# A two-layer decoder block on one core: work of one half placed inside the attention steps and tiles of the other

## The chip, the cores and the metric

The kernel runs on one core of a Trainium2 chip. The metric is device time in microseconds. Five engines with queues of their own work side by side: PE (matrix products; PEld is its weight load), DVE (vector operations), ACT (activation functions and scaled copies), POOL (vector operations and indirect DMAs) and SP (DMAs only). Each engine takes its instructions in the order in which they were issued; between engines there are only semaphores. In PSUM, where PE writes, the program names eight banks.

## The reference

The input `x` is 16 batches of 128 tokens by 128 channels, `ctx_768` 16 batches of 128 by 96. Each sublayer adds its result to x and normalizes (layer norm):

1. layer 0 attention: causal, 16 heads of 8 channels, softmax;
2. layer 0 "cross attention": the cosine of every projected token against every projected context row, 128 by 128 per batch, as it stands;
3. layer 0 experts: 8 experts (128 to 256 to 128, relu). The first expert of a token is its best logit's; its output, halved, is added to the token, and that goes to the second expert. The two outputs are weighed by their softmax values and summed; an inner layer norm with gamma and beta follows, then the outer one;
4. layer 1 attention: causal, 16 heads (a window of 128 on 128 tokens);
5. layer 1 cross attention: queries from x, keys and values from the context, 16 heads;
6. layer 1 experts: 16 experts, the best three of each token, weights normalized to 1.

## The kernel before

**Attention.** `attention_pe`, `attention_act`, `attention_dve` and `attention_pool` each run over steps i; a step has four groups g of four heads. In step i an engine works on batch i (scores, maximum, exp), still on batches i - 1 to i - 3 (transposed probabilities, values, output projection, sum and norm), and already on i + 1 (projections). The object `first` covers batches 0 to 15 of sublayer 1; `later` covers steps 16 to 47: sublayers 4 (to 31) and 5. `sequences` issues the steps, two in each turn of a hardware loop and the ends unrolled. Scores alternate between banks 0 and 1, transposed probabilities use 2 and 3, values write bank 4 or 5 by the parity of the batch, projections bank 6, outputs bank 7. fp32 probabilities are split into a rounded high part (`probsT_hi`, ACT, L643) and a rest (`probsT_lo`, DVE, L708).

**Cosine, routing of layer 0.** When `first` is done, `cosine_front_pe` and its fellows project tokens and context of eight batches, form dots and squared norms, scale, add x and normalize; then `route0_*` compute the logits, pick two experts per token by chained DVE operations (`pick`, L934), count the tokens before each one by matmuls with a triangular matrix (`prefix`) and give each token a slot in the memory of its expert's tiles (`placed`). `send_pool` (L1122) scatters the tokens by one indirect DMA per batch. Half 0 (batches 0 to 7) goes first, then half 1.

**Tiles.** `tiles_pe`, `tiles_act`, `tiles_dve`, `tiles_sp` work off tiles of 128 slots of one expert: SP loads four tiles (a quad), PE transposes them (L1150), two matmuls up (L1157), relu on ACT (L1196), two down (L1165), the bias on DVE. In a round that boosts (round 0 of layer 0), POOL scatters each result to the slot of the second expert (`back_pool`, L1248); in the others SP stores a quad. Layer 0 has four runs of 15 tiles, in the order: round 0 of half 0, round 0 of half 1, round 1 of half 0, round 1 of half 1. Round 1 of a half can load only when all of its round 0 is scattered. Layer 1 has two runs of 39 tiles.

**Combinations.** `fetch0_pool` and `fetch1_pool` gather each token's results by indirect DMA; `combine0_*` and `combine1_*` weigh, sum and normalize four batches at a time, after all tiles.

The order of the calls in the queues is that of the functions at the end of the file (L1463 to L1612). For DVE:

```python
            attention_dve(dve, first)
            for r in routes0:
                cosine_dve(dve, gates0, 2 * r.part)
                route0_dve(dve, r)
            tiles_dve(dve, moe0)
            for r in routes0:
                for g in range(2):
                    combine0_dve(dve, fusing, r, g)
            attention_dve(dve, later)
            for r in routes1:
                route1_dve(dve, r)
            tiles_dve(dve, moe1)
```

Of the kernel before, what the change touches and what calls it, by code (L numbers as in the profile page):

```python
# [6 lines left out]
B, T, C, H = 16, 128, 128, 16  # L7
# [5 lines left out]
GB = 4  # L13
# [9 lines left out]
PACK = 2 * FH + 2 + C  # L23
ROUND = 8388608.0
# [24 lines left out]
def decoder(nc, a, out, scratch):  # L49
    ctx = ExitStack()  # L50
    with ctx:
# [10 lines left out]
        ctx_all = sb("ctx_all", [128, B * CTX])  # L62
        ident = sb("ident", [128, 128])
        causal = sb("causal", [128, 128])
        ident_r = sb("ident_r", [128, 128], F32R)
        causal_r = sb("causal_r", [128, 128], F32R)
        sel = sb("sel", [128, 2, UN])
# [3 lines left out]
        sum_halves = sb("sum_halves", [128, 128])  # L71
        minus_half = sb("minus_half", [128, GB, 2])
        ln_eps = sb("ln_eps", [128, GB])
        zero_col = sb("zero_col", [128, 1])
        zero_row = sb("zero_row", [128, 128])

        w_qkv = sb("w_qkv", [128, 3 * C])
        bq0 = sb("bq0", [128, 1])
        bk0 = sb("bk0", [128, 1])
        bv0 = sb("bv0", [128, C])  # L80
        w_out0 = sb("w_out0", [128, C])
        bo0 = sb("bo0", [128, C])

        raw = sb("raw", [128, 8, 128])
        wT = sb("wT", [128, 8, 128])
        wv_cos = sb("wv_cos", [128, 128])
        wt_cos = sb("wt_cos", [CTX, 128])
        bvx = sb("bvx", [128, 1])
        btx = sb("btx", [128, 1])

        wqx = sb("wqx", [128, C])
        wkx = sb("wkx", [CTX, C])
        wvx = sb("wvx", [CTX, C])
        wox = sb("wox", [128, C])
        bq1 = sb("bq1", [128, 1])
        bk1 = sb("bk1", [128, 1])
        bv1 = sb("bv1", [128, C])
        bo1 = sb("bo1", [128, C])

        gate_w0 = sb("gate_w0", [128, E0])  # L100
        gate_b0 = sb("gate_b0", [128, E0])
        gate_w1 = sb("gate_w1", [128, E1])
        gamma = sb("gamma", [128, C])
        beta = sb("beta", [128, C])

        pack0 = sb("pack0", [128, E0, PACK])
        pack1 = sb("pack1", [128, E1, PACK])
        rank0 = sb("rank0", [128, E0])
        rank1 = sb("rank1", [128, E1])


        xs = sb("xs", [128, 2, C])
        cs = sb("cs", [128, 2, CTX])
        xT = sb("xT", [128, 2, 128])
        cT = sb("cT", [CTX, 2, 128])
# [22 lines left out]

        xgT = qg[:].rearrange("p h b c -> p h (b c)")
        x1T = sb("x1T", [128, 2, GB * 128])
        cgT = kj[0:CTX].rearrange("p h b c -> p h (b c)")
        yg = sb("yg", [128, 2, GB, C])

# [1526 lines left out]
```

## Time and profile before

| | |
|---|---|
| device time, median of 3 runs | 923.19 us (921.42 to 924.81) |
| device time of the profiled execution | 920.5 us |
| its span, first to last instruction | 918.5 us |
| granted clock of TensorE, mean | 0.870 |
| PE busy | 680.6 us (74%) |
| PEld busy | 533.8 us (58%) |
| DVE busy | 597.5 us (65%) |
| ACT busy | 586.6 us (64%) |
| POOL busy | 327.6 us (36%) |

Busy time is what an engine spends in instructions; "idle before" is its time without one ahead of a group, with what ended most of it. A granted clock of 1.00 is full speed, 2.4 GHz; 0.50 is 1.2 GHz. The shares are averages over stretches that differ a lot, so the stretches are read one by one further below.

### The profile page before, as it was taken

What the parts mean: (1) busy time and instruction counts of PE and PEld (TensorE: products, weight loads), DVE (VectorE), ACT (ScalarE), POOL (GpSimd) and SP (SyncE); (2) the same over time, 40 slices, a digit from 0 to 9 for tenths busy, and PEclk for the clock granted to TensorE, in tenths of its full rate; (3) what the DMA queues carried; (4) which work ended last, traced back from release to release, by engine and by line L of the source; (5) the groups of instructions that cost most, each with busy time, mean ns of one, the idle gap of its engine ahead of it and who ended that gap; (6) DMA issues with size and microseconds to landing.
All of it is one profiled execution on the core that took longest, in us unless ns stands there. A gap on an engine that the chain in (4) does not pass through costs nothing.

```text
span 918.5 us, 17359 instructions
## 1 busy us (share of the span) xinstructions
PE 680.6 (74%) x4196; PEld 533.8 (58%) x4196; DVE 597.5 (65%) x1700; ACT 586.6 (64%) x2394; POOL 327.6 (36%) x634
## 2 busy tenths in 40 slices
PE   6999999755687910079999999999998208999200
PEld 4777777534577810057777777777776208888200
DVE  5889888364564531348888888999995723555403
ACT  4999999541354631259999999999995005666301
POOL 1132222216563335322323223233331377145473
PEclk9999999987799965579999999999998558999655
DMA  5997000002143501000000000000000014455211
GB/s 146 286 336 234 0 0 1 1 1 59 53 145 108 142 23 46 0 1 1 1 0 0 0 1 1 1 1 0 0 1 1 22 54 142 122 142 145 64 51 31
DMA packets 57455, 54.33 MB, mean 59 GB/s; under 512 B 8384, under 2 KB 52720, under 8 KB 57008
## 3 DMA queue, kind: packets, MB, share of 16 engines
q1 hardware_dynamic: 50880, 39.92, 15.1%
q0 software_dynamic: 5792, 13.41, 4.7%
q8 instruction: 26, 0.43, 0.2%
q10 hardware_dynamic: 720, 0.27, 0.1%
q14 instruction: 37, 0.30, 0.1%
HBM read 37.29 MB, written 27.89 MB: 71 GB/s over the span
## 4 chain that ended last, share of the span: by engine, by line
PE 26%; ACT 11%; DVE 6%; POOL 6%; issue 5%; DVEq 1%; DMA 1%; ACTq 0%; POOLq 0%
ACT probs L672 6%; PE bank L524 6%; PE bank L1157 4%; PE bank L1165 3%; PE bank L531 3%; PE bank L546 3%; POOL slot_x L1127 3%; POOL w_raw L1394 2%; ACT probsT_hi L643 2%; PE bank L522 2%; DVE neg_max L702 1%; ACT o_raw L661 1%; PE bank L1150 1%; DVE qg L730 1%; ACT probs L1196 1%
## 5 line engine op out<-in xcount | busy, mean ns | idle before, releaser
L672 ACT ACTIVATE probs<-bank,neg_max 128x128 f32<-128x128 f32 x768 | 272.5, 375 | 26.3 <-DVE neg_max L702 22.6
L524 PE MATMUL bank<-kj,qg 128*128 128x512 f32 x384 | 199.4, 601 | 0.0
L672 ACT ACTIVATION_READ_ACCUMULATOR probs<-bank,neg_max 128x1 f32 x768 | 164.0, 213 | 0.0
L702 DVE TENSOR_REDUCE neg_max<-bank 128x4 f32<-128x512 f32 x192 | 132.0, 687 | 34.2 <-PE bank L524 27.9
L708 DVE TENSOR_TENSOR probsT_lo<-bank,probsT_hi 128x512 fp32r<-128x512 f32 x192 | 132.2, 689 | 20.2 <-ACT probsT_hi L643 17.9
L782 POOL TENSOR_TENSOR v_pad<-v_f,zero_row 128x64 fp32r<-128x64 f32 x96 | 28.9, 322 | 281.7 <-DVE v_f L739 275.5
L531 PE MATMUL bank<-ident,probs 128*128 128x128 f32 x768 | 119.0, 277 | 4.9 <-ACT probs L672 4.1
L1196 ACT ACTIVATE probs<-bank,probs 128x128 f32<-128x128 f32 x276 | 86.0, 364 | 53.8 <-PE bank L1157 53.8
L643 ACT ACTIVATE probsT_hi<-bank 128x512 fp32r<-128x512 f32 x192 | 118.4, 617 | 0.5 <-PE bank L531 0.5
L546 PE MATMUL bank<-probsT_hi,v_pad 128*128 128x256 f32 x384 | 109.5, 366 | 0.0
L1157 PE MATMUL bank<-x1T,probs 128*128 128x128 f32 x552 | 90.4, 289 | 10.1 <-DVE probs L1214 7.4
L531 PEld LDWEIGHTS bank<-ident,probs 128*128 128x128 f32 x768 | 85.6, 141 | 19.2 <-ACT probs L672 16.5
L1165 PE MATMUL bank<-pack,probs 128*128 x552 | 92.0, 290 | 0.7 <-ACT probs L1196 0.7
L1127 POOL DMA_INDIRECT slot_x<-x_all,r_slot_i x64 | 63.1, 987 | 61.9 <-DVE r_slot_i L1016 25.1
L1157 PEld LDWEIGHTS bank<-x1T,probs 128*128 128x128 f32 x552 | 75.5, 199 | 16.8 <-issue 11.6
L546 PEld LDWEIGHTS bank<-probsT_hi,v_pad 128*128 128x128 f32 x384 | 62.5, 191 | 34.1 <-issue 33.9
L1232 DVE TENSOR_TENSOR eo<-bank,pack 128x128 f32<-128x128 f32 x108 | 31.5, 291 | 77.0 <-PE bank L1165 76.2
L1165 PEld LDWEIGHTS bank<-pack,probs 128*128 128x128 f32 x552 | 73.8, 194 | 8.1 <-issue 1.6
L546 PE MATMUL bank<-probsT_lo,v_pad 128*128 128x256 f32 x384 | 77.0, 282 | 0.9 <-DVE probsT_lo L708 0.8
L524 PEld LDWEIGHTS bank<-kj,qg 128*128 128x128 f32 x384 | 69.3, 194 | 5.7
L568 PE MATMUL bank<-ident,xs 128*128 128x128 f32 x48 | 13.7, 286 | 73.1 <-ACT x_all L1334 67.8
L522 PE MATMUL bank<-causal_r,ident_r 128*128 128x512 f32 x128 | 62.6, 489 | 4.0 <-DVE kj L735 4.0
(217 smaller groups left out, 1191.1 us busy)
## 6 DMA issues: line engine op xcount, KB each, us to landing
slot_x<-in_zeros SPq DMA_DIRECT2D x2, 2560.0 KB, 27.6
xq<-slot_x SPq DMA_DIRECT2D x18, 256.0 KB, 3.3
slot_y<-eo SPq DMA_DIRECT2D x18, 256.0 KB, 2.4
slot_x<-in_empty SPq DMA_DIRECT2D x2, 1056.0 KB, 17.0
pack<-in_L_ffn_W SPq DMA_DIRECT2D x1, 2048.0 KB, 12.9
xq<-slot_x SPq DMA_DIRECT2D x6, 264.0 KB, 3.6
xq<-slot_b SPq DMA_DIRECT2D x6, 256.0 KB, 3.3
slot_b<-eo SPq DMA_DIRECT2D x6, 256.0 KB, 2.6
```

The source lines that it names most:

```text
L522: nc.tensor.matmul(bank[slot(g, 2)][:], ident_r[:], causal_r[:].unsqueeze(1).broadcast_to([128, HU, 128]), start=True, stop=False)
L524: nc.tensor.matmul(bank[slot(g, 2)][:], qg[:, par, g, :], kj[:, par].rearrange("p a b -> p (a b)"), start=not layer.causal, stop=True).the ...
L531: last = nc.tensor.transpose(bank[2 + slot(g, 2)][:, j * 128:(j + 1) * 128], probs[:, g, j, :], ident[:])
L546: last = nc.tensor.matmul(bank[4 + par][:, half * 256:(half + 1) * 256], v_pad[:, par, half, 128 * w:128 * w + 128], part[:, slot(g, 2), 2 ...
L643: nc.scalar.activation(probsT_hi[:, slot(g2, 2)].rearrange("p a b -> p (a b)"), bank[2 + slot(g2, 2)][:], ACT.Copy).then_inc(p.probsT, 1)
L672: ins = nc.scalar.activation(probs[:, g, j, :], bank[slot(g, 2)][:, j * 128:(j + 1) * 128], ACT.Exp, bias=neg_max[:, g, j:j + 1], accum_ou ...
L702: nc.vector.reduce_max(neg_max[:, g, :], sc, AX, negate=True).then_inc(p.max, 1)
L708: nc.vector.tensor_tensor(probsT_lo[:, slot(g2, 2)].rearrange("p a b -> p (a b)"), bank[2 + slot(g2, 2)][:], probsT_hi[:, slot(g2, 2)].rea ...
L1127: nc.gpsimd.indirect_dma_start(r.rows, bass.IndirectOffsetOnAxis(ap=r.slot_i[:, k, b:b + 1], axis=0), x_all[:, bass.ds((r.part * PB + b) * ...
L1157: last = nc.tensor.matmul(bank[2 + t % 2][:, cols(c)], wq_buf[:, t % 4, cols(c)], xqT[:, f % 2, j, :], start=True, stop=True)
L1165: last = nc.tensor.matmul(bank[4 + t % 2][:, 0:C], hidT[:, t % 2, c, :], packed[:, bass.ds(at + (FH + c * C), C)], start=(c == 0), stop=(c ...
L1196: ins = nc.scalar.activation(hidT[:, t % 2, c, :], bank[2 + t % 2][:, cols(c)], ACT.Relu, bias=wq_buf[:, t % 4, FH + c:FH + c + 1])
```

## The change

- **Loops.** Attention is unrolled fully (`p.steps()` in place of `sequences`), since each step now issues different things.
- **Inputs.** Weights and context come already transposed and packed side by side: ten loads and those of the tokens in place of some fifty. The weight transposes on PE are gone, and so are the context's transposes and copies in the cross layer. The packed experts of layer 1 are loaded into the same memory as those of layer 0, after all tiles of layer 0. PE waits for all constants before its first instruction.
- **Cosine inside `first`.** Three matmuls of 512 columns per four batches (`cosine_item_pe`, at g 0, into bank 4 or 5) prepare the projected context, its product with the weights, and a row of 1/norms spread over the partitions. Then, per batch, at g 2 of steps 3, 4, 6 and 7 after its own: a transpose of x, two matmuls of 192 columns (dots and the projected token, whose square ACT sums), a transpose of the normalized result, the logits. They write the bank that values of this batch will use; ACT copies them to `stage` at g 3, and values waits for it. `first` runs to step 22.
- **Routing of layer 0.** Picks of half 0 in step 15, its slots in step 16, its sends at the end of POOL's steps 16 (three), 17 (three) and 18 (two). Picks of half 1 between tiles 2 to 12, its slots ahead of tile 15's sums.
- **Order of the tiles of layer 0:** round 0 and round 1 of half 0, then round 0 and round 1 of half 1.
- **Combinations of layer 0:** half 0's between tiles of the last round, half 1's in steps 17 to 22 of the later attention.
- **Layer 1:** a transpose and the logits per batch inside the cross layer's steps; picks of half 0 in step 44, slots in 45 and 46, eight sends after each of POOL's steps 45 to 47; routing of half 1 between tiles 1 to 16, its 24 sends when its slots are placed; the combination of half 0 between tiles of half 1 (ACT at tiles 57 and 68, DVE at 60 and 71).
- In a tile, the two copies of weights and bias are one of 258 columns.

The core of the diff:

```diff
-        moe0 = Moe("m0", pack0, E0, [Run(routes0[part], NT0, 0, True) for part in range(PARTS)]
-                   + [Run(routes0[part], NT0, 1, False) for part in range(PARTS)])
+        moe0 = Moe("m0", E0, [Run(routes0[0], NT0, 0, True), Run(routes0[0], NT0, 1, False),
+                              Run(routes0[1], NT0, 0, True), Run(routes0[1], NT0, 1, False)])
...
                 if g == 0:
                     pe.wait_ge(p.v_parts, 2 * i + 2)
                     need(pe, p.o_raw, i - 1)
+                    if p.tail.now(i):
+                        pe.wait_ge(p.tail.kept, p.tail.done(i))
...
+            if kind == 0:
+                last = nc.tensor.matmul(into[0:XH, :], wt_aug[0:CTX + 1], ctx_T[:, bass.ts(q, GB * 128)],
+                                        start=True, stop=True)
+            elif kind == 1:
+                pe.wait_ge(c.item_kept, c.items(i - 1))
+                last = nc.tensor.matmul(into[:], wv_nat[0:XH], tI[:, GB * q:GB * (q + 1), 0:128], start=True, stop=True)
+            else:
+                pe.wait_ge(c.diag, q + 1)
+                last = nc.tensor.matmul(into[:], ones[:], diag.rearrange("p a b -> p (a b)"), start=True, stop=True)
...
+        def cosine_pe(pe, p, i, par):
...
+            if c.has(i, 4):
+                nc.tensor.matmul(into[:, DOTS_AT:DOTS_AT + GW], kept[:, 0:128], gw[:, b, :], start=True, stop=False)
+                last = nc.tensor.matmul(into[:, DOTS_AT:DOTS_AT + GW], bv_cols[0:XH], tI[:, b, :], start=False, stop=True)
+            if c.has(i, 7):
+                last = nc.tensor.matmul(into[:, LOGITS_AT:LOGITS_AT + E0], kept[:, X1_AT:X1_AT + 128], gate_w0,
+                                        start=True, stop=True)
+            if c.norms_at(i) is not None:
+                for b in range(GB):
+                    last = nc.tensor.matmul(into[:, NORMS_AT + b:NORMS_AT + b + 1], sqT[:, bass.ts(b, 128)],
+                                            ones[0:XH, 0:1], start=True, stop=True)
+            if c.has(i, 6):
+                pe.wait_ge(c.x1, i - 5)
+                last = nc.tensor.transpose(into[:, X1_AT:X1_AT + 128], batch(i - 6), ident)
+            if c.has(i, 3):
+                pe.wait_ge(p.x, i - 2)
+                last = nc.tensor.transpose(into[:, 0:128], batch(i - 3), ident)
+            last.then_inc(c.turned, 1)
...
+        def cosine_act(act, p, i, par):
...
+            ins = nc.scalar.activation(stage[:, par, lo:hi], made[:, lo:hi], ACT.Copy)
+            if c.has(i, 4):
+                ins = nc.scalar.activation(junk[:], made[:, V_AT:V_AT + XH], ACT.Square, accum_out=n2[:, par, :])
+            ins.then_inc(c.kept, 1)
...
+        def cosine_pool(pool, p, i):
...
+            if c.has(i - 1, 4):
+                nc.gpsimd.tensor_tensor(rv[:, par, :], n2[:, par, :], norm_floor[:, 0:1], ALU.add).then_inc(c.rv, 1)
+                nc.gpsimd.tensor_tensor(rv[:, par, :], rv[:, par, :], minus_half[:, 0:1], ALU.pow).then_inc(c.rv, 1)
+                nc.gpsimd.tensor_tensor(cosw[:, par, :], R_all[:, bass.ts(b, 128)], rv[:, par, :].broadcast_to([128, C]),
+                                        ALU.mult).then_inc(c.weights, 1)
...
+                pool.wait_ge(c.sum, b + 1)
+                nc.gpsimd.tensor_tensor(cosy[:, b % 2, :], cosw[:, par, :], batch(b), ALU.add).then_inc(c.y, 1)
...
+                if m.follows(tile.f) and j == 0:
+                    down(t - 1, late)
+                    late = None
+                    turn_quad(tile.f)
...
+            def beside0(i):
+                if i == 16:
+                    pool.wait_ge(routes0[0].placed, 2)
+                    send_pool(pool, routes0[0], [(0, b) for b in range(0, 3)])
...
+            def beside1(i):
+                if 2 * B + 13 <= i < 2 * B + 16:
+                    pool.wait_ge(routes1[0].placed, 1)
+                    send_pool(pool, routes1[0], [(i - 2 * B - 13, b) for b in range(PB)])
...
+            for r, run in ((routes1[0], lA), (routes1[1], lB)):
+                fetch1_pool(pool, r, run)
+                if r.part == 0:
+                    for g in range(2):
+                        joined1_pool(pool, mixing, g)
+                        spread1_pool(pool, mixing, g)
...
+            def beside_tiles1(t):
+                for i, at in ((0, lB.starts_at + 18), (1, lB.starts_at + 29)):
+                    if t == at + 3:
+                        sum1_dve(dve, mixing, i)
```

## Rows read from the trace of the kernel before

**Rows 1.** Stretches of the span: length, busy time (instructions) of each engine, clock, DMA.

```profile
10.16:171.99 161.83, 158.29 (x907) 117.64 (x908) 134.79 (x287) 143.14 (x649) 41.17 (x126) 1.00 0.44 131
171.99:236.43 64.44, 35.96 (x197) 25.92 (x195) 31.45 (x137) 21.91 (x48) 20.68 (x21) 0.76 0.08 21
236.43:326.61 90.18, 75.16 (x540) 67.87 (x540) 48.63 (x212) 46.77 (x140) 44.95 (x47) 0.95 0.39 118
326.61:398.08 71.47, 2.10 (x7) 1.54 (x7) 21.57 (x92) 17.06 (x45) 29.37 (x49) 0.51 0.06 18
398.08:705.77 307.69, 301.24 (x1749) 222.71 (x1750) 267.99 (x574) 283.73 (x1297) 85.99 (x270) 0.99 0.00 1
705.77:759.08 53.31, 12.67 (x92) 11.81 (x92) 23.23 (x82) 2.26 (x6) 27.13 (x28) 0.50 0.13 41
759.08:855.87 96.79, 93.05 (x702) 84.79 (x702) 47.82 (x228) 59.95 (x181) 43.09 (x46) 0.97 0.47 132
855.87:867.62 11.75, 0.00 (x0) 0.00 (x0) 7.82 (x33) 3.15 (x10) 5.76 (x10) 0.56 0.13 39
867.62:918.50 50.88, 0.00 (x0) 0.00 (x0) 7.96 (x32) 7.04 (x20) 28.76 (x34) 0.50 0.17 46
```

**Rows 2.** Chain of waits, 440 to 580 us: start, length, engine and line.

```profile
448.58 0.86 PE bank L524 x2
458.08 0.86 PE bank L524 x2
...
562.16 1.26 ACT probs L672 x7
571.25 1.26 ACT probs L672 x7
```

**Rows 3.** Timeline of the start: start, length, engine, line, operation, tiles.

```profile
5.21 0.45 PE L568 MATMUL bank<-ident,xs 128*128 128x128 f32 x1 [5.21 <-POOL xs L772]
...
8.70 0.75 DVE L730 SCALAR_TENSOR_TENSOR qg<-bank,bq,sel_q 128x512 f32<-128x512 f32 x1
```

**Rows 4.** Timeline of PE in a causal step.

```profile
97.89 1.02 PE L524 MATMUL bank<-kj,qg 128*128 128x512 f32 x2
98.75 0.39 PE L577 MATMUL bank<-xT,w_qkv 128*128 128x128 f32 x2
```

**Rows 5.** Groups of instructions, 60 to 140 us: count, busy us, mean ns.

```profile
L643 ACT ACTIVATE probsT_hi<-bank 128x512 fp32r<-128x512 f32 x34 | 20.9, 615 | 0.0
...
L795 POOL TENSOR_TENSOR rs<-ve,minus_half 128x1 f32<-128x1 f32 x8 | 4.4, 548 | 0.6
L776 POOL TENSOR_TENSOR xb<-x_all,bo 128x128 f32<-128x128 f32 x9 | 4.1, 460 | 0.0
```

**Rows 6.** Timeline of POOL's sends for layer 1.

```profile
728.15 0.96 POOL L1127 DMA_INDIRECT slot_x<-x_all,r_slot_i  x1 [0.30 <-issue]
729.41 0.95 POOL L1127 DMA_INDIRECT slot_x<-x_all,r_slot_i  x1 [0.31 <-issue]
```

**Rows 7.** DMA issues: count, KB each, median us from issue to landing.

```profile
xq<-slot_b SPq DMA_DIRECT2D x6, 256.0 KB, 3.3
...
slot_b<-eo_rows,xq POOLq DMA_INDIRECT x30, 2.4
```

**Rows 8.** Stretches around a stand of PE and in layer 1's tiles.

```profile
280.90:283.70 2.80, 0.08 (x1) 0.00 (x0) 1.01 (x5) 0.13 (x1) 1.99 (x2) 1.00 0.57 187
283.70:287.20 3.50, 3.42 (x16) 3.42 (x17) 0.41 (x2) 1.22 (x3) 0.00 (x0) 0.52 0.36 112
...
785.00:840.00 55.00, 53.34 (x417) 48.80 (x416) 28.54 (x140) 34.29 (x104) 20.79 (x23) 1.00 0.49 135
```

**Rows 9.** Timeline of DVE and POOL near the end of layer 0's tiles.

```profile
319.86 1.99 DVE L1213 COPY probs<-pack 128x256 f32 x1 [0.23 <-issue]
...
320.41 1.28 POOL L1342 TENSOR_TENSOR w_raw<-x_all,beta 128x512 f32<-128x512 f32 x1
...
322.04 0.28 DVE L1213 COPY probs<-pack 128x256 f32 x1
```

More of the change, by code:

```diff
@@ new lines, in logits_pe @@
+        def logits_pe(pe, p, i, par):
+            c = p.tail
+            if not c.now(i):
+                return
+            into = bank[4 + par]
+            if i == 2 * B + 13:
+                pe.wait_ge(routes1[0].found, 1)
+            if c.has(i, 4):
+                pe.wait_ge(c.kept, c.done(i - 1))
+                last = nc.tensor.matmul(into[:, 128:128 + E1], stage[:, 1 - par, 0:128], gate_w1, start=True, stop=True)
+            if c.has(i, 3):
+                pe.wait_ge(p.x, i - 2)
+                last = nc.tensor.transpose(into[:, 0:128], batch(i - 3 - c.lo), ident)
+            last.then_inc(c.turned, 1)
@@ new lines, in picks_dve @@
+        def picks_dve(dve, r, ranks, logged):
+            dve.wait_ge(*logged)
+            chained(dve, r, nc.vector.reduce_max(r.best[:], r.logits, AX))
+            yield
+            need(dve, r.soft, 2 * r.part)
+            nc.vector.tensor_tensor(r.left_a, r.logits, each(r.best[:], r.n), ALU.subtract).then_inc(r.left, 1)
+            dve.wait_ge(r.left, r.part + 1)
+            yield
+            for k in range(r.top):
+                yield from pick(dve, r, k, r.left_b if k else r.left_a, ranks.unsqueeze(1).broadcast_to([128, PB, r.n]))
@@ L1077, in route1_dve @@
[L1077 to L1092 removed]
+            yield
@@ L1191, in tiles_act @@
             keep_quad(0)
-            for t, (f, run, q, j) in enumerate(m.tiles):
+            for tile in m.tiles:
+                t = tile.t
                 act.wait_ge(m.up, t + 1)
@@ L1198, in tiles_act @@
                 ins.then_inc(m.h, 1)
[L1199 to L1210 removed]
+                if tile.j == min(1, m.quads_of[tile.f].n - 1) and tile.f + 1 < m.quads and not m.follows(tile.f + 1):
+                    keep_quad(tile.f + 1)
@@ new lines, in tiles_act, with tiles_dve, weights @@
+                if t + 1 < len(m.tiles) and m.tiles[t + 1].f != tile.f and m.follows(tile.f + 1):
+                    keep_quad(tile.f + 1)
+                beside(t)
+        def tiles_dve(dve, m, beside):
+            place = {}
+            def weights(tile):
+                t = tile.t
+                if tile.j == 0:
+                    dve.wait_ge(tile.run.route.owners, tile.run.route.part + 1)
+                    for k, at in enumerate(owners(mybir.EngineType.DVE, tile.run, tile.q, m.n)):
```

1445 lines of the change are left out of this document (763 added, 682 removed).

## The prediction

> **What bounds the kernel now.** I read the stretches first [rows 1]: the two attention stretches take 161.83 and 307.69 us, and in them PE, DVE and ACT are all busy for most of the time. The rest, some 440 us, is work in which the engines take turns: after the first attention 64.44 us (cosine, norms, logits, routing, sends) with PE busy 35.96; the tiles of layer 0, 90.18; the combinations of layer 0, 71.47 with PE busy 2.10; routing of layer 1, 53.31 with PE busy 12.67; its tiles, 96.79; the combination of half 0, 11.75; fetch and combination of half 1, 50.88. Then the chain of waits inside attention [rows 2]: a causal step repeats after 9.50 us and its pieces are PE's, a step of the cross layer after 9.09 us and its pieces are ACT's. So a moved operation costs full price in a causal step if PE does it, and hides only in what the bound engine leaves.
>
> All sums are made against the profiled execution: span 918.5 us, device time 920.5, 2.7 us under the median of the runs shown, 923.19.
>
> **The change, stretch by stretch.**
>
> *Start.* PE's first transpose now waits for all constants. Before it ran at 5.21 and the first use of the constants by DVE stood at 8.70 [rows 3]: +3.5 us (bounds 0, if the wider loads land earlier, and 6).
>
> *First attention.* PE gets per batch two matmuls of 192 columns (dots), two transposes, one for the logits, and per four batches three of 512 columns and four for the norms. 512 columns in fp32 take 0.86 us at full clock: two passes from 97.89 to the next line at 98.75 [rows 4]; by columns 192 take 0.32, 128 take 0.22, a one-pass transpose 0.11. The small ones still load new weights in two passes; no row gives them alone at full clock, so I take 0.22 as for 128 columns (below: 0.05 by their columns; above: 0.86). Per step 0.64 + 0.22 + 0.22 + 0.65 + 0.22 = 1.95 us. ACT gets an item copy of at most 0.62 per step (512 columns, [rows 5]), a stage copy under that, and a square with its accumulator read: some 1.6, of which its idle 0.5 us per step in this stretch (143.14 busy of 161.83 [rows 1]) hides a third. So PE stays the bound, and there is a new hand-over in each step: values of head group 0 writes the bank that ACT has just copied (the wait on `kept` at g 3). PE has 1.8 us of its own work between them (four transposes, scores, the projection), ACT needs 0.62 + about 0.9 and a start: I take 0.4 us of waiting. Together 2.35 us on some 14 full steps: +33 us (bounds: +20, if the hand-over is free and the small matmuls cost their columns; +50 at 3.5 us a step).
>
> *The drain of the first attention.* Before, 16 steps of 9.50 from 10.16 end at 162.2 and the last batch at 171.99: 9.8 us of drain. Now steps 16 to 22 carry the last cosines, all slots of half 0 (16 chained DVE operations) and eight sends, and POOL's queue links them: in a step POOL does xb 0.46, two for 1/norm and two for each of two rstd (0.55 for the power, an estimated 0.2 for the add), two of 0.46 for weights and sum [rows 5], gaps of 0.1, waits for DVE of some 1.3: 5.5 us; the three sends that stand at the end of steps 16 and 17 add 3 x 1.26 = 3.8 (728.15 to 729.41 in [rows 6]), and the next step's norm waits behind them in the queue. So 9.5 + 2.5 (half of the slots' links stand between DVE's sum and its statistics) for step 16, 9.5, 8.3, then 4.1, 4.1 and 2 for the last transposes and logits: 40 us (bounds 25, if POOL's operations overlap DVE's; 48). Tiles of layer 0 start at 10.16 + 3.5 + 152 + 33 + 40 = 238.7, before at 236.43: +2.3. Moving the 64 us inside hence gains nothing at this end; what follows the tiles does gain.
>
> *Tiles and combinations of layer 0*, before 90.18 + 71.47 = 161.65 us to the first scores of the later attention. The order becomes round 0 and round 1 of half 0, then of half 1. Round 0 goes at POOL's pace of 1.26 us a tile, 2 + 15 x 1.27 = 21 us for 15 tiles. Round 1 needs all its scatters: DVE's two sums (0.6, an estimate), POOL's last issue (1.3), 2.4 to landing, 3.3 for the load [rows 7], transposes and copy 1.2: 9 us in which PE stands, twice, where before the other half's round lay between. After 2.8 us of such idling (from 280.9) the granted clock was 0.52 for 3.5 us [rows 8], which is the 1.2 GHz level: 1.7 us lost each time. Round 1: 417 matmuls in 55 us at nine a tile [rows 8] are 1.19 a tile, 17.7 us. Twice 49.4 is 98.8; routing of half 1 (its slots, some 5 us of DVE) lies in the first 9 us of standing, its eight sends (10.1 us of POOL) in round 1 of half 0. The combinations of half 0 add DVE 2 x 2.6 and 2.9 us of sums and statistics to the last round (21.57 busy for four in [rows 1], 5.4 each), where DVE has some 0.45 us a tile to spare: +5. Then the second batch group's second normalization, its four POOL operations and ACT's four are left (6.5 us), and the fill of attention as before (4.7): first scores 115 us after the start of the tiles (bounds 100 and 130), -46.7. This is the largest gain: 71 us of combinations become about 16 exposed.
>
> *Later attention*, 307.69. Half 1's combinations stand in steps 17 to 22: ACT 24 scaled copies or 8.6 us (17.06 for four groups [rows 1]), DVE 10.8 us in bursts of 2.6 to 2.9; ACT's spare 0.5 a step and DVE's 1.1 hide a part: +9.5 (bounds 3 and 15). Eight fetches (10 us of POOL) and the second pack load run beside. Logits replace the context's transpose and copy: +2. Routing of half 0 of layer 1 puts picks in step 44 and slots in 45 and 46: before, the two halves' chains were 23.23 us of DVE [rows 1], 11.6 each, some 13 with the gaps between chained operations (an estimate); DVE is busy 0.87 of this stretch, so +10 (bounds 5 and 13). Its 24 sends, eight after each of steps 45 to 47, are 10.1 us each, and the next step's xb stands behind them in POOL's queue; DVE's y waits for it. Past 1.9 us of POOL's other work each the steps of 9.09 grow by 2.4 and 2.8, and the first drain step, an estimated 4.6 us without exps, by 7.3: +12.5 (bounds 5 and 18). So 341.7; and of the 53.31 us before the tiles 1.8 is left: 395.0 becomes 377.5 with the rest, 361.0 before to 343.5: -17.5.
>
> *Tiles of layer 1 to the fetch of half 1*, before 96.79 + 11.75 = 108.5 us. Half 0: 2 + 39 x 1.19 = 48.4, plus routing of half 1: 13 us of DVE, of which its idle half a microsecond a tile over 13 tiles hides 7, plus 1.5 of prefix matmuls on PE: 55. But half 1's 24 sends can start only when its slots are placed, 23.5 us in, and before they ran right behind half 0's: 23.5 + 30.3 + 2.2 to landing + 3.3 for the load = 59.3, and PE's queue stands at that quad's transposes since 53: the half ends at 62.5. Its last store and 24 fetches (30 us) end at 95.5; POOL's sum stands behind all 24, and DVE waits for it ahead of tile 60's weights, which it reaches at about 87: a stall of 10 us. With 3.9 us of sums the tiles go on at 101; 17 tiles and 5 us of the second group's combination end at 126, the store at 129: +20.5 (bounds 5 and 35). What follows, 50.88, stays.
>
> Sum: 918.5 + 2.3 - 46.7 - 17.5 + 20.5 = 877.1 us of span, 879 of device time; against runs with this median, 882. I say 880.
>
> **A rule weighed.** DVE's copy of 256 columns took 1.99 us where POOL had a 512-column add in it [rows 9], against 0.28 for the next copy of that line. The Trainium skill, SBUF — State Buffer, section "SBUF: two separate sides", says that VectorE and GpSimd share a port pair that one instruction holds to its end, and that a VectorE operation with two SBUF inputs also waits for it; the row agrees with it. By it the change puts two more 0.46 us POOL operations beside DVE's two-input sums in each step of the first attention.
>
> **Rivals.**
> 1. *POOL's queue hides.* The links counted as serial overlap: drain 25 instead of 40, sends 5 instead of 12.5, no stall at tile 60. 880 - 15 - 7.5 - 10 = 848. For it: POOL is busy only 327.59 of 918.5 in all [rows 1]. Against: issue order, each send 1.26 us with no gap [rows 6].
> 2. *DVE is held by POOL.* Two operations of 0.46 us per step delay DVE's maximum in 16 steps: +15, 895. For it: [rows 9]. Against: DVE is not the bound in a causal step, and has over a microsecond spare.
> 3. *The bank hand-over decides; the slower side.* If ACT reaches its copy not right after PE's transposes but a whole exp group later (1.4 us, four exps), PE waits 1.8 us in each step at `kept`. In the first attention alone that is 14 x 1.4 more, 900. From 1.5 us in all 29 steps that have the wait it becomes slower than before: 880 + 29 x 1.5 = 923.5; at 1.8, 932. For it: ACT is the bound of the cross layer [rows 2], so it may be late there. Against: being the bound, it is what the step waits for anyway, and it copies 144 columns only.
> 4. *The hidden work only moves*: every moved operation costs what it did. Then 71 + 53 us come back less the stalls: same as before. Against: PE idle 69 of 71.47 us and 41 of 53.31 [rows 1] while POOL and DVE alternate; in attention each is hidden by another.
>
> **How the numbers follow.** Forecast (865 to 893) 0.56; rival 1 (835 to 865) 0.20; rival 2 and the mild form of 3 (893 to 917) 0.17; slower form of 3, 0.05; rival 4, 0.02. The range 845 to 912 leaves some 2 in 10 out, mostly above and below in the drains and stalls, whose bounds add up to about 30 either way. What can be told from no change is 0.3%, 2.8 us, as the runs before spread over 3.4: faster 0.93, same 0.02, slower 0.05.
>
> **What would show it.** Right: causal steps of 11.5 to 12.3 us in the first attention and 9.5 in the later one; tiles of layer 0 start within 10 us of 239; two gaps of PE of 8 to 10 us, each ahead of a round 1, with the clock at its lower level behind them; first scores of the later attention near 353; steps 44 to 48 longer with POOL's sends ahead of xb; tiles of layer 1 some 60 us earlier than before; DVE waiting some 10 us for POOL's sum at tile 60. Wrong: first steps of 13 us or more with PE waiting for ACT, which is rival 3; a start of the tiles before 225, which is rival 1; or a drain in which another engine than POOL is late.

## The result and the profile after

The changed kernel takes 908.44 us (median of 3 runs, 907.36 to 911.05) against 923.19: the ratio is 0.9857, 95% interval 0.9836 to 0.9878. It is faster by 14.7 us; 880 and a gain of 43 were forecast. The time lies in the range, but the gain is a third of the forecast. The profiled execution took 911.05 us, its span is 909.2. The readings below are of the two profiled executions, whose spans differ by 9.3 us only (918.5 and 909.2): the one before lay 2.7 us under its median, this one 2.6 above.

The stretches that answer to [rows 1], in the same order (start and end of the stretch, its length, busy time of PE, PEld, DVE, ACT and POOL, clock, DMA share, GB/s):

```profile
14.46:229.41 214.95, 197.93 (x1075) 140.14 (x1075) 153.40 (x374) 162.83 (x701) 87.29 (x234) 0.95 0.22 77
229.41:243.21 13.80, 5.88 (x17) 3.67 (x17) 3.81 (x14) 2.06 (x9) 8.53 (x21) 0.50 0.25 69
243.21:357.13 113.92, 83.77 (x558) 74.56 (x558) 54.85 (x210) 51.95 (x157) 54.57 (x63) 0.85 0.31 93
357.13:367.09 9.96, 2.10 (x8) 1.53 (x7) 4.30 (x14) 2.40 (x7) 2.02 (x6) 0.64 0.91 350
367.09:721.23 354.14, 312.27 (x1793) 231.34 (x1793) 289.43 (x657) 295.22 (x1320) 126.86 (x320) 0.95 0.05 16
721.23:723.03 1.80, 1.08 (x3) 0.68 (x4) 0.71 (x4) 0.47 (x2) 0.20 (x1) 0.50 0.00 1
723.03:855.23 132.20, 101.29 (x729) 92.56 (x729) 57.64 (x223) 64.28 (x194) 52.43 (x59) 0.89 0.34 95
855.23:857.82 2.59, 0.00 (x0) 0.00 (x0) 0.29 (x1) 0.00 (x0) 0.00 (x0) 1.00 0.49 134
857.82:909.20 51.38, 0.00 (x0) 0.00 (x0) 7.95 (x32) 5.85 (x16) 28.64 (x34) 0.51 0.17 49
```

The four stretches between the attentions and the tiles have shrunk as meant: 64.44 to 13.80, 71.47 to 9.96, 53.31 to 1.80, 11.75 to 2.59. That is 172.8 us. What took them in has grown by 158.7: the first attention by 53.1, the tiles of layer 0 by 23.7, the later attention by 46.5, the tiles of layer 1 by 35.4; start and tail grew by 4.3 and 0.5. Against the forecast:

| end of | forecast | measured | error of this part |
|---|---|---|---|
| first attention with drain (first tile, layer 0) | 238.7 | 243.21 | +4.5 |
| tiles and combinations of layer 0 (first later scores) | 115 long | 123.88 | +8.9 |
| later attention (first tile, layer 1) | 343.5 long | 355.94 | +12.4 |
| tiles of layer 1 (fetch of half 1) | 129 long | 134.79 | +5.8 |
| tail | 50.88 long | 51.38 | +0.5 |

The errors have one sign and add up to the 32.1 us between 877.1 and 909.2 of span. No single wait explains them, and 2.6 us of them are the place of this execution above its median.

Where steps are counted below, a step is the time from one "first maximum of a step" on DVE to the next. Four such rows of the changed kernel (timeline of DVE: start, length, engine and line, operation, idle time before and what ended it), at steps 2, 14, 36 and 44:

```profile
37.81 0.69 DVE L675 TENSOR_REDUCE neg_max<-bank 128x4 f32<-128x512 f32 x1 [0.74 <-PE bank L518]
...
181.50 0.69 DVE L675 TENSOR_REDUCE neg_max<-bank 128x4 f32<-128x512 f32 x1 [0.47 <-PE bank L518]
...
573.85 0.69 DVE L675 TENSOR_REDUCE neg_max<-bank 128x4 f32<-128x512 f32 x1 [0.74 <-ACT probs L645]
...
651.78 0.69 DVE L675 TENSOR_REDUCE neg_max<-bank 128x4 f32<-128x512 f32 x1 [0.75 <-ACT probs L645]
```

So a step takes 143.69 / 12 = 11.97 us in the first attention, and 77.93 / 8 = 9.74 in the cross layer with logits, against 9.50 and 9.09 [rows 2].

### The profile page after: what moved, and what is told of

Read it like the earlier page. It is cut to its first block and busy times, and to the rows that moved or that the text cites. A ratio compares the mean times of both kernels' runs of the same rounds, so it can differ in the third digit from the quotient of the medians.

```text
span 909.2 us, 16187 instructions
## 1 busy us (share of the span) xinstructions
PE 706.4 (78%) x4188; PEld 546.0 (60%) x4188; DVE 578.2 (64%) x1551; ACT 586.6 (65%) x2407; POOL 362.2 (40%) x744
## 5 line engine op out<-in xcount | busy, mean ns | idle before, releaser
L645 ACT ACTIVATION_READ_ACCUMULATOR probs<-bank,neg_max 128x1 f32 x768 | 160.2, 209 | 0.0
L1251 ACT ACTIVATE hidT<-bank,wq_buf 128x128 f32<-128x128 f32 x276 | 85.6, 364 | 83.6 <-PE bank L1204 83.6
L1204 PE MATMUL bank<-xqT,wq_buf 128*128 128x128 f32 x552 | 98.0, 307 | 32.7 <-DVE wq_buf L1270 25.1
L525 PE MATMUL bank<-front,probs 128*128 128x128 f32 x768 | 118.2, 277 | 3.8 <-ACT probs L645 2.7
L1204 PEld LDWEIGHTS bank<-xqT,wq_buf 128*128 128x128 f32 x552 | 81.4, 213 | 42.1 <-DVE wq_buf L1270 23.7
L1212 PE MATMUL bank<-pack,hidT 128*128 x552 | 97.8, 304 | 7.3 <-ACT hidT L1251 7.2
L525 PEld LDWEIGHTS bank<-front,probs 128*128 128x128 f32 x768 | 88.6, 142 | 11.9 <-ACT probs L645 10.5
L1212 PEld LDWEIGHTS bank<-pack,hidT 128*128 128x128 f32 x552 | 80.4, 209 | 14.6 <-issue 10.2
L544 PEld LDWEIGHTS bank<-probsT_lo,v_pad 128*128 128x128 f32 x384 | 59.2, 190 | 10.7 <-DVE probsT_lo L681 10.6
```

What stands on the lines that cost most here:

```text
L525: last = nc.tensor.transpose(bank[2 + slot(g, 2)][:, j * 128:(j + 1) * 128], probs[:, g, j, :], ident[:])
L544: last = nc.tensor.matmul(bank[4 + par][:, half * 256:(half + 1) * 256], v_pad[:, par, half, 128 * w:128 * w + 128], part[:, slot(g, 2), 2 ...
L645: ins = nc.scalar.activation(probs[:, g, j, :], bank[slot(g, 2)][:, j * 128:(j + 1) * 128], ACT.Exp, bias=neg_max[:, g, j:j + 1], accum_ou ...
L1204: last = nc.tensor.matmul(bank[2 + t % 2][:, cols(c)], wq_buf[:, t % 4, cols(c)], xqT[:, tile.f % 2, tile.j, :], start=True, stop=True)
L1212: last = nc.tensor.matmul(bank[4 + t % 2][:, 0:C], hidT[:, t % 2, c, :], pack[:, bass.ds(at + (FH + 2 + c * C), C)], start=(c == 0), stop= ...
L1251: ins = nc.scalar.activation(hidT[:, t % 2, c, :], bank[2 + t % 2][:, cols(c)], ACT.Relu, bias=wq_buf[:, t % 4, FH + c:FH + c + 1])
```

## The experiments

Two theories stood against each other. **A**: work put beside other work costs what the trace shows at its very place, that is its whole length ahead of the next link of the chain, less the slack there; so the same work in smaller pieces, or one place earlier in its queue, gives time back. **B**: the engines are full, the work costs what it costs, and only leaving it out helps. All times are against the kernel before (ratio of the changed kernel: 0.9857).

**1. Half 1's combinations in single pieces.**

```diff
-                for at, k in ((17, 2), (18, 3)):
-                    if (i, g) == (at + 1, 2):
-                        sum0_dve(dve, fusing, k)
+                u = 4 * i + g
+                for k, at in ((2, 17), (3, 21)):
+                    if 0 <= u - (4 * at + 5) <= GB:
+                        sum_piece(dve, k, u - (4 * at + 5))
...
```

> Half 1's combinations of layer 0 keep every operation, but issued one batch at a time, one small piece after each group of heads, over steps 17 to 26 of the later attention in place of bursts of four in steps 17 to 22. Changed kernel: 908.4 us; its steps 16 to 31 took 167.2 us against 150.9 before. Theory A, a burst costs its length less the slack at its place: the 16 steps come down to 153 to 157, time 895 to 899. Theory B, the engines have no room and work moved beside costs what it is: ACT 9.2 us and DVE 10.5 us of it remain, steps 165 to 168, time 906 to 910.

900.78 us, ratio 0.9761 (0.9736 to 0.9786). The changed kernel at step 18 (timeline of DVE, ACT and PE):

```profile
395.92 1.40 DVE L1425 SCALAR_TENSOR_TENSOR tt<-once,r_gate,zt 128x128 f32<-128x128 f32 x4
397.36 0.87 DVE L1363 BATCH_NORM_STATS2 gst<-tt 128x6 f32<-128x128 f32 x4
398.30 0.38 DVE L1366 BATCH_NORM_AGGREGATE gmv<-gst 128x2 f32<-128x6 f32 x4
398.60 0.66 DVE L675 TENSOR_REDUCE neg_max<-bank 128x4 f32<-128x512 f32 x1
...
399.29 0.37 ACT L645 ACTIVATE probs<-bank,neg_max 128x128 f32<-128x128 f32 x1 [2.10 <-DVE neg_max L675]
...
399.91 0.51 PE L544 MATMUL bank<-probsT_lo,v_pad 128*128 128x256 f32 x2 [1.60 <-DVE probsT_lo L681]
```

DVE's burst of 2.7 us stands ahead of the maximum, ACT waits 2.10 for the maximum, and PE 1.60 behind both. Now steps 16 to 31 as one stretch in three kernels: changed, in pieces, and with the combinations left out (experiment 5):

```profile
369.60:536.80 167.20, 157.71 (x873) 115.53 (x873) 139.77 (x316) 147.20 (x655) 56.55 (x148) 0.97 0.04 12
```

```profile
370.50:527.90 157.40, 151.72 (x874) 112.25 (x874) 137.29 (x317) 147.21 (x655) 56.56 (x148) 1.00 0.04 13
```

```profile
368.80:520.40 151.60, 150.52 (x873) 112.39 (x873) 129.84 (x273) 139.89 (x639) 45.65 (x128) 0.99 0.04 13
```

ACT is busy 147.2 us in the first two, to a hundredth the same, and DVE 139.8 and 137.3; yet the stretch is 9.8 us shorter. The forecast of theory A (153 to 157) was missed by 0.4, that of B (165 to 168) by 7.6; the time lies 1.8 us above A's 895 to 899.

Not all of the 9.8 us are the bursts' own length. PE is busy 6 us longer in the first of the three rows than in the second, for 873 matmuls and 874, and the granted clock is 0.97 there. Behind PE's wait of 1.60 us the clock fell to its lower level, first row below, and it did so twice more, at 414.40 and 438.40. The kernel of experiment 2, whose edit does not touch steps 16 to 31, ran them without such a fall, second row:

```profile
400.90:404.40 3.50, 3.50 (x10) 2.37 (x11) 2.04 (x5) 2.48 (x11) 3.26 (x8) 0.51 0.00 0
```

```profile
362.97:527.18 164.21, 153.20 (x873) 112.36 (x873) 139.73 (x317) 147.03 (x655) 56.29 (x148) 1.00 0.04 12
```

So 3.0 of the 9.8 us are the clock (167.20 to 164.21), and 6.8 the bursts (164.21 to 157.40). In the traces of experiments 6 and 7, which leave these steps as they are, the clock fell twice and the stretch took 165.35. PE's first wait in experiment 2 was 1.60 us as well, so that wait alone does not decide whether the clock falls.

**5. Half 1's combinations left out** (the third stretch above is of this kernel; the tokens of half 1 go on as they were).

```diff
-                    if (i, g) == (at, 0):
-                        combine0_act(act, fusing, k)
...
-                    if (i, g) == (at + 1, 2):
-                        sum0_dve(dve, fusing, k)
-                    if (i, g) == (at + 3, 1):
-                        full0_dve(dve, fusing, k)
...
```

> Half 1's combinations of layer 0 are left out (the tokens of half 1 go on as they were; eight copies of one column stand for the last operation). It prices the whole term that the prediction put at 9.5 us: the changed kernel's steps 16 to 31 took 167.2 us, with single pieces 157.4, before 150.9. Theory A (the operations disturb the chain of a step, and pieces still do so a little): steps 151 to 153, so price 14 to 16. Rival, other things than the combinations are slow there (the fetches, the load of the experts, full unrolling): steps stay above 156.

894.55 us in one run. The stretch takes 151.60, as before the change (150.9): the price of these combinations was 15.6 us in the trace of the changed kernel, 5.8 of it for the work itself, 6.8 for standing in bursts and 3.0 for the clock behind them. Fetches, the load of the experts and the unrolling cost at most 0.7 us there.

**2. ACT's copy to stage one place earlier.**

```diff
                 for g in range(UN):
+                    if g == 3:
+                        (cosine_act if p is first else logits_act)(act, p, i, par)
                     b2, g2 = (i, g - 2) if g >= 2 else (i - 1, g + 2)
                     ...
-                    if g == 3:
-                        (cosine_act if p is first else logits_act)(act, p, i, par)
```

> ACT's copy to stage is issued ahead of its copy of probsT_hi in group 3, in both attentions; the work is the same. Hand-over theory: in the cross layer PE waits 0.81 us a step for this copy, so steps 36 to 43 go from 9.75 to 9.25 us and the time to 902 to 904; the first attention, where PE is busy 132.0 of 134.2 us, does not change. Rival, the copy's own 0.31 us on ACT is the price: steps stay at 9.6 to 9.75 and the time at 907 to 909.

897.80 us, ratio 0.9735 (0.9714 to 0.9757): more than either theory said. The four rows of this kernel that answer to those of the changed one:

```profile
37.51 0.69 DVE L675 TENSOR_REDUCE neg_max<-bank 128x4 f32<-128x512 f32 x1 [0.55 <-PE bank L518]
...
176.36 0.69 DVE L675 TENSOR_REDUCE neg_max<-bank 128x4 f32<-128x512 f32 x1
...
563.71 0.69 DVE L675 TENSOR_REDUCE neg_max<-bank 128x4 f32<-128x512 f32 x1
...
637.71 0.69 DVE L675 TENSOR_REDUCE neg_max<-bank 128x4 f32<-128x512 f32 x1
```

The cross layer's step is 74.00 / 8 = 9.25 us, 0.49 less, as expected. But the step of the first attention is 138.85 / 12 = 11.57, 0.40 less, where I had expected nothing, since PE's row there showed no idle time. PE's timeline shows why, first of the changed kernel, then of this one:

```profile
116.14 0.38 PE L578 MATMUL bank<-first_c,oT 128*128 128x128 f32 x2
116.70 0.47 PE L544 MATMUL bank<-probsT_hi,v_pad 128*128 128x256 f32 x2 [0.18 <-issue]
```

```profile
113.51 0.39 PE L578 MATMUL bank<-first_c,oT 128*128 128x128 f32 x2
113.65 0.48 PE L544 MATMUL bank<-probsT_hi,v_pad 128*128 128x256 f32 x2
```

From start to start it is 0.56 us against 0.14. The missing 0.42 is the wait for the copy, since it goes with the copy's place; the timeline shows 0.18 of it as idle, put down to "issue", and hides the rest under the drawn-out end of the matmul before.

**6. One small matmul left out** (the bias product of the dots, so the cosines lack their bias).

```diff
-                nc.tensor.matmul(into[:, DOTS_AT:DOTS_AT + GW], kept[:, 0:128], gw[:, b, :], start=True, stop=False)
-                last = nc.tensor.matmul(into[:, DOTS_AT:DOTS_AT + GW], bv_cols[0:XH], tI[:, b, :], start=False, stop=True)
+                nc.tensor.matmul(into[:, DOTS_AT:DOTS_AT + GW], kept[:, 0:128], gw[:, b, :], start=True, stop=True)
```

> In the cosine of each batch the second matmul of the dots (192 columns on 64 rows, for the bias) is left out. Its row shows 0.52 us in the changed kernel; the prediction gave 0.32 to one. If PE sets the causal step, steps 4 to 14 of the first attention become 0.4 to 0.55 us shorter each (12.3 to 11.8) and the drain some 2 us shorter: 899 to 902. If the chain over ACT's copy sets it, and PE's time lies beside it, the steps stay within 0.1 us: 907 to 910.

905.98 us in one run; steps 4 to 14 take 131.0 us in all where they took 134.1, 0.29 each. It is between the two: of 0.5 us of PE's time 0.3 shows, and PE's idle time in steps 8 to 11 rises from 0.7 (48.38 busy of 49.10) to 2.3 us (45.38 of 47.70). PE alone does not set this step.

**3. The join among the fetches.**

```diff
-                fetch1_pool(pool, r, run)
...
+                fetch1_pool(pool, r, run, {} if r.part else {
+                    (1, 2): lambda: joined1_pool(pool, mixing, 0), (1, 3): lambda: spread1_pool(pool, mixing, 0)})
...
```

> In layer 1 POOL joins the first group of half 0 after 18 of the 24 fetches, not after all of them. Theory: DVE's wait of 12.57 us ahead of tile 60 was for this sum behind the fetches; it goes, and the tiles end 10 to 12 us earlier: 897 to 899. Rival, the wait only moves to the next place (the second group's sum, the store, ACT's copies): gain under 4 us, 905 to 908.

899.44 us, ratio 0.9736 (0.9707 to 0.9766). The changed kernel: POOL's last fetch and its sum behind it, DVE that waits for the sum, and the tile of PE that waits for DVE. Then PE's wait in this kernel:

```profile
819.12 0.94 POOL L1450 DMA_INDIRECT once<-slot_y,r_slot_i  x1 [0.30 <-issue]
820.09 1.27 POOL L1481 TENSOR_TENSOR zt<-zt,x_all 128x512 f32<-128x512 f32 x1
...
821.47 1.14 DVE L1497 SCALAR_TENSOR_TENSOR tt<-once,r_gate,zt 128x128 f32<-128x128 f32 x4 [9.56 <-POOL zt L1481]
...
825.37 1.22 PE L1204 MATMUL bank<-xqT,wq_buf 128*128 128x128 f32 x4 [12.57 <-DVE wq_buf L1270]
```

```profile
819.26 1.23 PE L1204 MATMUL bank<-xqT,wq_buf 128*128 128x128 f32 x4 [5.07 <-DVE wq_buf L1270]
```

DVE's wait for POOL, forecast at 10 us, was 9.56; with DVE's own burst of 3.7 behind it PE stood for 12.57. Here DVE waits 2.03 for POOL, so 7.5 us go at this place, and what is left of PE's wait, 5.07, is in the main the burst. The second group's sum comes earlier as well. The first expectation came near (899.44 for 897 to 899), though the wait did not go as a whole.

**4. Half 0's combinations after all tiles of layer 0**, as before the change.

```diff
             attention_dve(dve, first, beside0)
             tiles_dve(dve, moe0, beside_tiles0)
+            for i in range(2):
+                sum0_dve(dve, fusing, i)
+            for i in range(2):
+                full0_dve(dve, fusing, i)
-                for i, at in ((0, r1B.starts_at), (1, r1B.starts_at + 5)):
-                    if t == at + 4:
-                        sum0_dve(dve, fusing, i)
...
```

> Half 0's combinations of layer 0 all stand after the last tile, as before the change, in place of between tiles of the last round. The last round took 31.9 us and the stretch from its end to the first later scores 10.0. By the prediction's sum hiding costs 5 us and saves some 20, so undoing it: round 18 to 20 us, then 24 to 30, time 910 to 916. By theory A the bursts cost the tiles nearly what they save: 905 to 910.

908.77 us, ratio 0.9863 (0.9831 to 0.9894): no difference. The last round, changed (its first 7.39 us, then all of it) and here:

```profile
325.21:332.60 7.39, 6.70 (x28) 6.06 (x29) 1.54 (x2) 3.31 (x10) 5.33 (x6) 0.50 0.52 154
325.21:357.13 31.92, 24.14 (x135) 21.33 (x135) 16.06 (x60) 17.33 (x53) 14.14 (x21) 0.78 0.23 68
```

```profile
323.85:345.00 21.15, 19.56 (x135) 17.55 (x135) 8.03 (x26) 12.32 (x38) 5.51 (x6) 0.88 0.36 104
```

Both do 135 matmuls; beside the combinations they take 10.8 us more. Part of that is again the clock (0.78 against 0.88): PE is busy 24.14 us for 19.56. From the end of the round to the first later scores it is 21.96 us here (345.00 to 366.96) against 9.96. So hiding saved 12 and cost 10.8.

**7. The sends of the first drain together.**

```diff
-                    send_pool(pool, routes0[0], [(0, b) for b in range(0, 3)])
-                if i == 17:
-                    send_pool(pool, routes0[0], [(0, b) for b in range(3, 6)])
                 if i == 18:
-                    send_pool(pool, routes0[0], [(0, b) for b in range(6, PB)])
+                    send_pool(pool, routes0[0], [(0, b) for b in range(PB)])
```

> The eight sends of half 0 of layer 0 stand together at the end of POOL's step 18, in place of three, three and two at the ends of steps 16, 17 and 18. In the drain each send in POOL's queue delays the next batch's norm by 1.26 us: without the six of steps 16 and 17 the chain of the drain reaches step 18 7.6 us earlier, and the six then stand behind it: by the queue theory the last cosines wait for eight sends instead of two, so the tiles start about where they did, 243 plus or minus 2, and the time is 907 to 910. Rival, sends early hide in POOL's waits: tiles 5 us later, 913.

907.10 us, ratio 0.9857 (0.9832 to 0.9882); first tile at 243.41 against 243.21. As the queue theory said: POOL's queue sets the length of the drain, wherever in it the sends stand.

**9 and 10. The order of the rounds, and the picks in the first round.**

```diff
-        moe0 = Moe("m0", E0, [Run(routes0[0], NT0, 0, True), Run(routes0[0], NT0, 1, False),
-                              Run(routes0[1], NT0, 0, True), Run(routes0[1], NT0, 1, False)])
+        moe0 = Moe("m0", E0, [Run(routes0[0], NT0, 0, True), Run(routes0[1], NT0, 0, True),
+                              Run(routes0[0], NT0, 1, False), Run(routes0[1], NT0, 1, False)])
...
-                if t == r1A.starts_at:
+                if t == 13:
                     chain["slots"] = route0_dve(dve, routes0[1], bank[6])
...
```

> The four runs of tiles of layer 0 in the order of the kernel before (round 0 of half 0, round 0 of half 1, then the second rounds); half 1's slots are placed ahead of tile 13's weights, all else as changed. The two stands of PE ahead of a second round (6.7 and 7.3 us, each with a slow clock behind it) should go; in their place PE stands once ahead of half 1's first round, for slots (5.6 us), eight sends (10.1), landing 2.2 and load 3.7: 14 to 22 us. If the reorder as such gained or lost much, the time moves by more than 5; from these rows it is within 5: 904 to 912. By the prediction (two stands of 9 plus 1.7 each of clock against one) the old order would be up to 7 us better.

923.96 us, ratio 1.0008 (0.9989 to 1.0027): without the new order the whole gain is gone. My expectation was wrong. PE's timeline of this kernel:

```profile
290.01 1.11 PE L1196 MATMUL bank<-front,xq 128*128 128x128 f32 x4 [20.79 <-DMA xq<-slot_x]
...
347.30 1.22 PE L1212 MATMUL bank<-pack,hidT 128*128 x4 [9.04 <-ACT hidT L1251]
```

The stand ahead of half 1's first round is 20.79 us, at the upper end of what I had allowed; and ACT, whose first combination stood at the place of the new order, held the last round for 9.04 us until half 0's results were fetched. Part of that is the place and not the order; no run separates them, so what is shown is only that the order is worth at most some 15 us with the combinations where they are.

> The picks and slots of half 1 of layer 0 stand in the second round of half 0 (tiles 15 to 27) in place of tiles 2 to 15. Read is only the first round: it took 26.1 us where 21 were forecast. If DVE's chained picks held it up: 22 to 23. If the slow clock of its first tiles and POOL's scatters did: 25 to 26. The whole gets later (sends behind their slots), 912 to 925.

```diff
-                if 2 <= t < 2 + PICKS_0:
+                if 15 <= t < 15 + PICKS_0:
                     go("picks", 1)
...
-                if t == r1A.starts_at:
+                if t == 27:
                     chain["slots"] = route0_dve(dve, routes0[1], bank[6])
...
```

925.35 us in one run; the first round took 24.8 us (242.53 to 267.33) against 26.1. The picks cost it 1.3; the rest of the 5.1 us over the forecast is not theirs. The first tiles run at the clock's lower level, as those of the last round do: the 325.21 row above has 0.50 for 7.39 us, with PE idle for 7.3 us ahead of it, and the first tiles of all are like it, with PE busy 5.88 of the 13.80 us ahead of them:

```profile
243.21:250.60 7.39, 6.70 (x28) 6.07 (x29) 0.79 (x3) 3.05 (x8) 1.25 (x2) 0.50 0.00 0
```

By an estimate from this row, half of the 6.70 us of matmuls, some 3.4, are the clock's price; the forecast had 1.7 for each stand and nothing for the first round.

**8 and 11. Together.** The pieces, the earlier copy and the join, and a start in which the cosine's constants are waited for where they are used; then the same with layer 1's combination of half 0 over single tiles, its second group beside the fetches of half 1, and joins among those fetches.

```diff
-        first_act = [(first_c[:], a["first"]), (cos_c[:], a["cosine"])]
+        first_act = [(first_c[:], a["first"])]
+        cos_act = [(cos_c[:], a["cosine"])]
...
+                    fetch1_pool(pool, r, run, {(0, 2): lambda: spread1_pool(pool, mixing, 1),
+                                               (1, 2): lambda: joined1_pool(pool, mixing, 2),
+                                               (1, 3): lambda: spread1_pool(pool, mixing, 2)})
```

> Together: pieces (gave 7.7 us), the copy to stage first (10.6), the early sum of the join (9.0), and a start in which PE, DVE and POOL wait for the cosine's constants only where they use them (the constants' load landed at 8.72 us of the span, that of the first layer's at 5.2: 3.4 us). If the four lie in different places of the chain they add up: 908.4 - 30.7 is 878 (874 to 882). If they share waits, 885 to 890.

881.93 us, ratio 0.9582 (0.9558 to 0.9605). Most of the gains add up: the three changes gave 0.0339 of the ratio one by one, and together with the start 0.0275 (0.9857 less 0.9582). The difference, 6 us, is about what the intervals leave open. The start gave 1.2 us in place of 3.4: freed from the cosine's constants, DVE waited for those of the first layer until 7.57.

> Pieces, copy to stage first and the freed start as in the mix that gave 881.9, and in layer 1 the combination of half 0 in pieces over single tiles, joined after 15 of the 24 fetches, its second group beside the fetches of half 1; groups of half 1 joined and normalized between the fetches. The join alone left DVE a wait and bursts of 5.07 and 2.87 us ahead of tiles in layer 1: some 9 us less there and 4 in the tail: 866 to 872. If the fetches, whose 30 us end the kernel, only start earlier and the joins between them delay them as much: 875 to 880.

876.73 us, ratio 0.9478 (0.9451 to 0.9506): faster than the kernel before and the changed one. The tiles of layer 1 to the fetch of half 1 take 117.5 us there (704.91 to 822.40), 17.3 less than in the changed kernel; the tail grew to 54.1, since POOL's sums among the fetches delay them. The time lies in the second of the two expectations (875 to 880). By the ratios, though, it gains 0.0104 or 9.6 us on the mix and not 5.2, as the kernel before took 920.96 us beside the mix and 923.12 here; that is between the two, and the tail grew by far less than the tiles gained.

## Why the prediction was wrong, point by point

**What held.** *Start*: +4.3 for +3.5; the wait was for the cosine's constants. *First attention*: 15 steps from 17.00 to 192.7 take 175.7 us against 140.8 before, +34.9 for +33. The hand-over at `kept` had its size, 0.40 a step (forecast 0.4; experiment 2). That the sum came out is in part luck: a full step, of those from 4 to 14, grew by 2.71 (134.12 us for 104.28 over eleven) and not by 2.35, so PE's own work is some 2.3 and not 1.95 (the dots take 0.94 for 0.64, 113.18 to 114.12 in the rows at the end); the four steps ahead of them, which lack parts of it, grew by 5.0 in all. *Drain*: tiles at 243.21 for 238.7, POOL's sends ahead of the next norm as described, each send 1.26 to 1.29 us, as in [rows 6] (POOL, and DVE that waits for it):

```profile
216.32 0.98 POOL L1178 DMA_INDIRECT slot_x<-x_all,r_slot_i  x1 [0.30 <-issue]
217.61 0.96 POOL L1178 DMA_INDIRECT slot_x<-x_all,r_slot_i  x1 [0.30 <-issue]
218.59 0.41 POOL L756 TENSOR_TENSOR xb<-x_all,first_c 128x128 f32<-128x128 f32 x1
...
220.32 0.29 DVE L923 SCALAR_TENSOR_TENSOR cosw<-cosw,stage 128x128 f32<-128x128 f32 x1 [5.80 <-POOL cosw L907]
```

*Routing and sends of layer 1*: steps 44 to 46 grew by 12.4, from step 47 to the tiles by 14.1 (31.9 for 17.87), together 26.5 for 22.5 + 1.8:

```profile
713.96 0.96 POOL L1178 DMA_INDIRECT slot_x<-x_all,r_slot_i  x1 [0.30 <-issue]
714.94 0.42 POOL L756 TENSOR_TENSOR xb<-x_all,late_c 128x128 f32<-128x128 f32 x1
...
715.90 0.66 PE L591 MATMUL bank<-front,o_raw 128*128 128x128 f32 x2 [8.34 <-DVE y L727]
```

*The stand for half 1's sends*: PE waits 4.35 until 782.89, which is 59.9 us in; forecast 59.3. *DVE's wait at tile 60*: 9.56 for 10. Of the other signs, the stands of PE ahead of a second round were 6.68 and 7.30 us for 8 to 10, the first later scores came at 367.09 for 353, and the tiles of layer 1 began 36 us earlier than before, not 60. (The prediction's clause "395.0 becomes 377.5" is a slip; its sum goes by the 343.5 that follows, which is right.)

**The step that failed** is the one that priced work beside other work by what the bound engine leaves on average. It stands in the prediction three times, and each time too low:
- "the combinations of half 0 add ... +5": 10.8 (experiment 4). This was to be the core of the largest gain; all but 1.2 us of the hiding is given back in the round it hides in.
- "ACT's spare 0.5 a step and DVE's 1.1 hide a part: +9.5": 15.6 (experiment 5), 6.8 of it by bursts and 3.0 by the clock that fell behind them (experiments 1 and 2). The same work in pieces still costs 5.8.
- "Logits replace the context's transpose and copy: +2": 5.5 over steps 32 to 43 (114.97 us from the first maximum of step 32 to that of step 44, 109.48 before), of which 3.9 is the wait in eight of them for a copy of 0.31 us that stood one place too late (experiment 2). This is rival 3 in its mild form, in the layer for which I had argued it away: "being the bound, it is what the step waits for anyway". ACT was late, and PE's wait became part of its next step.

These three are 5.8 + 6.1 + 3.5 = 15.4 of the 32.1 us. The rest are sizes: the first round of layer 0 5.1 (a clock at its lower level at its start, which I had charged only to the second rounds), layer 1's tiles 5.8, start to drain 4.5, the routing and sends 2.2, small ones 3.1. Against that the two stands were shorter (6.68 and 7.30 for 9). Of layer 1's 5.8, only 1.3 lie ahead of the end of the stall (102.3 us in, for 101), and 4.5 in the last 17 tiles, 29.9 us for 25, in which the clock is at its lower level at first and the second group's burst holds PE for another 2.87:

```profile
825.37:832.00 6.63, 6.63 (x35) 6.63 (x36) 2.02 (x8) 2.41 (x8) 1.45 (x4) 0.57 0.22 59
825.37:855.23 29.86, 23.96 (x143) 22.32 (x143) 11.64 (x48) 15.35 (x47) 4.29 (x9) 0.79 0.19 52
```

**Rivals.** 1 (POOL's queue hides) is refuted by the drain, by experiment 7 and by the stall at tile 60. 2 (DVE held by POOL) does not show: DVE's maxima take 0.69 us at steps 2 and 14, with the cosine's POOL operations in these steps, and at steps 36 and 44; and DVE's new sum of two operands in SBUF (L923) takes 0.28 to 0.29 us in all 16 batches. The rule weighed for it (the Trainium skill, SBUF — State Buffer, section "SBUF: two separate sides", that VectorE and GpSimd share a port pair) is not contradicted by that, only without weight at this place. Nor do [rows 9] show that POOL's add held the copy of 1.99 us: the copy began at 319.86, the add 0.55 us later; what held it stays open. 3 was true at 0.4 to 0.5 a step, not at 1.5. 4 (hidden work only moves) was given 0.02; with 163.5 of 172.8 us given back (158.7 and 4.8 at start and tail) it came nearer than the forecast.

**The range.** The terms that missed ended on the upper side of what I had allowed (15.6 just above 3 to 15; 123.9 in 100 to 130; 26.3 in 5 to 35). They did not scatter independently: a wrong rule for hidden work pushed them one way.

## What to carry to other kernels

Price work that is placed beside a busy loop by the link that it stands in front of: its length less the slack at that very place, not the engine's spare time per step. (This rule is an inference: no run here priced a burst by it ahead of time.) What the runs show is that the same instructions in single pieces between the links, or one place earlier in the queue, gave back 9.8 of 15.6 us, the clock's part with them, and 0.4 to 0.5 us a step. And when many small hidings are summed, their errors share a sign, so the range has to be made from the rule and not from the terms.

## What was not expected of the hardware

- A wait of 0.42 us on PE appeared as 0.18 us of idle time, since a row's matmul is drawn to a modelled end. Starts of neighbouring rows, in two kernels, show such a wait; PE's busy share (131.99 of 134.2 us in steps 4 to 14) does not.
- The time of an 8-column matmul in two fp32 passes is not in proportion to its columns: it (L851) held PE for 0.24 to 0.32 us from start to start (114.12 to 114.36, 126.50 to 126.82), where 192 columns (L848) held it for 0.42 (113.18 to 113.60):

```profile
113.18 0.49 PE L848 MATMUL bank<-once,stage 128*128 128x192 f32 x2
113.60 0.59 PE L849 MATMUL bank<-once,cos_c 64*128 64x192 f32 x2
114.12 0.39 PE L851 MATMUL bank<-late_c,stage 128*128 128x8 f32 x2
114.36 0.31 PE L859 MATMUL bank<-front,x_all 128*128 128x128 f32 x1
```

- The same bursts with the same first wait of PE (1.60 us) were followed by three falls of the clock in steps 16 to 31 of one trace, by two in the traces of experiments 6 and 7, and by none in that of experiment 2; the stretch took 167.20, 165.35 and 164.21 us.
